# Two residual convolution layers on one core: first tiles of layer 1 postponed, the statistics' last stage behind the third product

## The edit

In DVE's order of stages the stage `late1` moves from between the second and third product of the second half-step to behind the third. The tiles of layer 1 that were split at the end of an image's layer 0 (both in the second half-step) are now split one step later, together with that step's own two: in each half-step one before and one after layer 0's tile, on ScalarE and GpSimd alike. The scaled tile of layer 1 gets two buffers. The other parts of the kernel, the router among them, are unchanged.

```diff
@@ -94,7 +94,7 @@
         seams = [[sb(f"seams{k}_{j}", [P, QU + 1, 2, WP], F16) for j in range(2)] for k in range(2)]
         rw = [None] + [sb(f"rw{m}", [P, QT, W]) for m in range(1, N_OPS)]
         base = [sb(f"base{t}", [P, QT, W]) for t in range(2)]
-        scaled = [sb(f"scaled{k}", [P, QT, W]) for k in range(2)]
+        scaled = [[sb("scaled0_0", [P, QT, W])], [sb(f"scaled1_{j}", [P, QT, W]) for j in range(2)]]
         w_v1 = sb("w_v1", [P, 3, 2, 2 * C], F16)
         w_l1 = sb("w_l1", [P, 3, 2, 2 * C], F16)
         w_v2 = sb("w_v2", [P, 3, 2, 2 * C], F16)
@@ -286,13 +286,17 @@
             return s // NU - 1 if s % NU == 0 and 0 < s <= G else None
 
 
-        def split1_tiles(s, t):
-
-            if not has(s - LAG + SPLIT1):
+        def tile_of(s, tile):
+
+            return s - LAG + SPLIT1 + tile // TU, tile % TU
+
+        def split1_tiles(s, t, early):
+
+            if not has(s - LAG + SPLIT1) or out0_event(s) is not None:
                 return ()
-            if out0_event(s) is None:
-                return (t,)
-            return ((), range(TU))[t]
+            if out0_event(s - 1) is not None:
+                return ((-TU, 1 - TU), (0, 1))[t][0 if early else 1:][:1]
+            return () if early else (t,)
 
 
         @block.sync
@@ -652,7 +656,7 @@
                 order = (("residual", "router", "sum", "router", "router", "router", "router", "sum", "early", "product",
                           "product", "product", "late", "x"),
                          ("residual", "sum", "router", "router", "router", "router", "router", "router", "sum",
-                          "product", "mid1", "product", "late1", "product", "x"))
+                          "product", "mid1", "product", "product", "late1", "x"))
                 for t in range(TU):
                     k = s * TU + t
                     streams = dict(sum=sum_stages(k - 1), residual=residual(k - LAG * TU - 1),
@@ -695,8 +699,9 @@
                 act.wait_ge(coef_ready[layer], n + 1)
                 if layer == 0:
                     act.wait_ge(x_in[g % X_LOADS], x_count(g))
-                need(act, lo_ready[layer], j)
-                nc.scalar.activation(scaled[layer][:], src, ACT.Identity, bias=c[:, 3:4],
+                slots = len(scaled[layer])
+                need(act, lo_ready[layer], j - slots + 1)
+                nc.scalar.activation(scaled[layer][j % slots][:], src, ACT.Identity, bias=c[:, 3:4],
                                      scale=c[:, 2:3]).then_inc(scaled_ready[layer], 1)
                 old = g - NORM_UNITS
                 if has(old):
@@ -709,9 +714,9 @@
                 nc.scalar.activation(norm[layer][:, norm_q(u, t), HI, PADW:PADW + W], src, ACT.Identity,
                                      bias=c[:, 3:4], scale=c[:, 2:3]).then_inc(hi_ready[layer], 1)
 
-            def split1(s, t):
-                for tile in split1_tiles(s, t):
-                    split_tile(1, s - LAG + SPLIT1, tile)
+            def split1(s, t, early):
+                for tile in split1_tiles(s, t, early):
+                    split_tile(1, *tile_of(s, tile))
 
             def exps(g):
                 act.wait_ge(exp_in, g + 1)
@@ -760,6 +765,7 @@
                         hidden(x_event(s, 2))
                     if t == 1 and has(s + 1) and out0_event(s) is None:
                         weights_row(s + 1)
+                    split1(s, t, True)
                     if has(s + SPLIT0):
                         split_tile(0, s + SPLIT0, t)
                     if t == 0 and has(s + 2):
@@ -768,7 +774,7 @@
                         stats_root(1, out0_event(s))
                         if has(s + 1):
                             weights_row(s + 1)
-                    split1(s, t)
+                    split1(s, t, False)
 
             stats_root(0, 0)
             hidden(0)
@@ -785,7 +791,7 @@
                 dst = norm[layer][:, norm_q(place(g)[1], t), :, PADW:PADW + W]
                 pool.wait_ge(scaled_ready[layer], j + 1)
                 pool.wait_ge(hi_ready[layer], j + 1)
-                nc.gpsimd.tensor_tensor(dst[:, :, LO, :], scaled[layer][:], dst[:, :, HI, :],
+                nc.gpsimd.tensor_tensor(dst[:, :, LO, :], scaled[layer][j % len(scaled[layer])][:], dst[:, :, HI, :],
                                         ALU.subtract).then_inc(lo_ready[layer], 1)
 
             def add_weighted(k):
@@ -799,12 +805,14 @@
 
             def step(s):
                 for t in range(TU):
+                    for tile in split1_tiles(s, t, True):
+                        low_part(1, *tile_of(s, tile))
                     if has(s + SPLIT0):
                         low_part(0, s + SPLIT0, t)
                     if has(s):
                         add_weighted(s * TU + t)
-                    for tile in split1_tiles(s, t):
-                        low_part(1, s - LAG + SPLIT1, tile)
+                    for tile in split1_tiles(s, t, False):
+                        low_part(1, *tile_of(s, tile))
 
             for s in range(FIRST_STEP, LAST_STEP + 1):
                 step(s)
```

## The program it belongs to

```python
def _gn(v, G=16, eps=1e-5):
    ...                      # mean and variance over (C // G, H, W) of each image
def layer0(x, ...):          # x is normalised
    g = jnp.mean(x, axis=(2, 3))
    glog = jax.nn.relu(g @ gw1.T + gb1) @ gw2.T + gb2
    logits = glog[:, :, None, None] + einsum('bchw,nc->bnhw', x, sw) + sb
    w = softmax(logits)      # best two of four kept and made to sum to 1, for each pixel
    out = x * w[:, 0:1]
    out = out + conv3x3(x, k1, kb1) * w[:, 1:2]
    out = out + conv3x3_dilated2(x, k2, kb2) * w[:, 2:3]
    out = out + avgpool3x3(x) * w[:, 3:4]
x = x + layer0(_gn(x), ...)
x = x + conv3x3(_gn(x), weight) + bias
```

## Baseline

| what | value |
|---|---|
| time, median of 3 runs | 4469.33 us (4464.28 to 4480.06) |
| profiled execution, own time | 4469.92 us |
| its span | 4468.1 us |
| PE busy | 4226.2 us (95%) |
| DVE busy | 3563.1 us (80%) |
| ACT busy | 2822.7 us (63%) |
| POOL busy | 2402.9 us (54%) |
| mean granted clock of TensorE | 0.986 |

### One profiled run, no edit

The page is one execution under the profiler, slowest core; times in us unless marked ns, Lnnn a source line. Parts: engine busy times, 40 slices in busy tenths (PEclk is TensorE's granted clock), DMA queues, the critical chain, the costliest instruction groups (busy, mean ns, idle before and its releaser), DMA issues.

```text
span 4468.1 us, 186852 instructions
## 1 busy us (share of the span) xinstructions
PE 4226.2 (95%) x77504; PEld 2051.6 (46%) x77504; DVE 3563.1 (80%) x7923; ACT 2822.7 (63%) x4719; POOL 2402.9 (54%) x2052
## 2 busy tenths in 40 slices
PE   3889999999999999999999998999999999999996
PEld 1434444444454444444444444444444444444442
DVE  7788888888888878888888887888888888887762
ACT  3556666666666656666666665666666666666654
POOL 2445555555555555555555554555555555555542
PEclk9989999999999999999999999999999999999999
DMA  6658989899898988989989997998989999997866
GB/s 190 147 140 213 246 236 242 239 249 247 230 242 234 247 230 231 242 228 251 238 232 244 239 241 211 249 241 234 249 236 251 242 238 244 240 234 204 219 162 177
DMA packets 350622, 1017.36 MB, mean 228 GB/s; under 512 B 74576, under 2 KB 93264, under 8 KB 349776
## 3 DMA queue, kind: packets, MB, share of 16 engines
q1 hardware_dynamic: 349776, 1005.33, 85.3%
HBM read 257.41 MB, written 134.22 MB: 88 GB/s over the span
## 4 chain that ended last, share of the span: by engine, by line
PE 78%; DVE 12%; issue 4%; POOL 2%; DMA 1%; ACT 1%; SPq 1%; DVEq 0%; ACTq 0%; POOLq 0%
PE p_l L886 20%; PE p_v L886 20%; PE p_dil L896 18%; PE p_pool L906 13%; PE p_w L877 3%; PE p_misc L857 3%; DMA seams<-norm 1%; POOL base L798 1%; PE p_misc L866 1%; DVE image L578 1%; DVE rw L611 1%; DVE bst L584 1%; DVE p_v L605 1%; DVE rw L617 1%; POOL base L795 1%
## 5 line engine op out<-in xcount | busy, mean ns | idle before, releaser
L788 POOL TENSOR_TENSOR norm<-scaled,norm 128x512 f16<-128x512 f32 x1024 | 1122.2, 1096 | 1730.5 <-ACT norm L709 1730.5
L746 ACT ACTIVATE rw<-p_w 128x512 f32<-128x512 f32 x1024 | 555.3, 594 | 1425.1 <-PE p_pool L877 1425.1
L886 PE MATMUL p_l<-norm,w_l 128*32 128x512 f16 x9216 | 1101.0, 382 | 39.4 <-DVE image L594 20.9
L886 PE MATMUL p_v<-seams,w_v 128*32 128x512 f16 x9216 | 1129.7, 389 | 6.5 <-issue 6.5
L886 PE MATMUL p_v<-norm,w_v 128*32 128x512 f16 x9216 | 1128.7, 389 | 7.0 <-issue 7.0
L896 PE MATMUL p_dil<-dil_wins,w_v 128*32 128x512 f16 x18432 | 1097.8, 379 | 9.1 <-issue 8.9
L886 PE MATMUL p_l<-seams,w_l 128*32 128x512 f16 x9216 | 1104.5, 381 | 1.4 <-issue 1.4
L699 ACT ACTIVATE scaled<-image,coef 128x512 f32<-128x512 f32 x1024 | 839.6, 820 | 108.0 <-POOL norm L788 69.7
L709 ACT ACTIVATE norm<-image,coef 128x512 f16<-128x512 f32 x1024 | 833.9, 814 | 4.1 <-DMA seams<-norm 3.8
L795 POOL TENSOR_TENSOR base<-base,rw 128x512 f32<-128x512 f32 x512 | 655.8, 1281 | 223.4 <-DVE rw L611 217.8
L906 PE MATMUL p_pool<-norm,w_pool 128*32 128x512 f16 x6144 | 756.7, 380 | 12.4 <-ACT rw L746 12.0
(11 more groups left out here) (87 smaller groups left out, 5156.7 us busy)
## 6 DMA issues: line engine op xcount, KB each, us to landing
seams<-norm SPq DMA_DIRECT2D x832, 325.0 KB, 6.2
dil_wins<-norm SPq DMA_DIRECT2D x1856, 130.0 KB, 3.6
image<-in_x SPq DMA_DIRECT2D x256, 512.0 KB, 6.1
out_y<-image SPq DMA_DIRECT2D x256, 512.0 KB, 4.2
xs<-in_x SPq DMA_DIRECT2D x468, 256.0 KB, 7.1
seams<-norm SPq DMA_DIRECT2D x192, 260.0 KB, 4.8
dil_wins<-norm SPq DMA_DIRECT2D x192, 97.5 KB, 2.9
seams<-norm SPq DMA_DIRECT2D x192, 65.0 KB, 4.6
```

The source lines that it names most:

```text
L746: nc.scalar.activation(rw[m][:], spread_bank(m)[:], ACT.Copy, scale=UNSCALE[m]).then_inc(rw_ready, 1)
L788: nc.gpsimd.tensor_tensor(dst[:, :, LO, :], scaled[layer][:], dst[:, :, HI, :], ALU.subtract).then_inc(lo_ready[layer], 1)
L886: last = mm(dst[b * C:b * C + C, :, :], weights[:, kw, wp, tap * C:tap * C + C], rows, start=m == 0, stop=m == len(todo) - 1)
```

## Timing with the edit

Change in run time: +1.5%.

The changed kernel took 4537.62 us (median, 4531.14 to 4550.80) beside 4469.84 us for the kernel before: ratio 1.0153, 95% interval 1.0122 to 1.0184. It is slower by 68 us. The profiled execution took 4532.85 us, its span is 4531.1 us, 63.0 us more than before.

The account below looks back on a forecast made before the run. TensorE was taken to bound the kernel; about 43 us at image ends plus some 8 for the chain of x, less some 8 for DVE's late start, gave about 43 us less: 4426 us, range 4406 to 4454.

Parts of the forecast that it names:

- TensorE is the bound: Whole kernel: TensorE is busy 4226 of 4468 us, so only its idle time and low-clock stretches can be won.
- TensorE's wait for the third product moves the time: Between 500 and 2700 us, 20.2 us of TensorE's waits are for DVE's third product, 16 times.
- the third product would come earlier at an image's end: End of an image's layer 0: with the chain behind it, the third product could start near 1950.2 instead of 1952.40.
- TensorE's next spread would not stand for it: End of an image's layer 0: TensorE's next spread stands 1.95 us for the third product; this wait should go.
- the step that took 2.0 us of waiting and 1.7 us of slow clock as won: End of an image's layer 0: about 2.0 us of waiting and 1.7 us of slow clock should go per image.
- 11 or 12 of 15: Image ends counted as winning 3.7 us each, about 43 us; some others lie at a loop's turn.
- The term for that return: Half-step after the moved chain: DVE starts late, its next third product holds TensorE about 0.5 us per image, some 8 us back.
- the four tiles crowd one step of ScalarE and GpSimd: Step after layer 0's end: four layer 1 tiles crowd ScalarE and GpSimd, which have room; no cost was counted.
- For the chain of x 0.5 us per image was counted as won: Other step of an image with a moved chain: something like 0.8 us won, summed as 15 times 0.5, some 8 us.
- The sentence on the other side: Strongest contrary case: wait and slow clock return half a step later, layer 1's seam copies land late; about 4485 us; slower 0.05.
- Its seam copies: In the contrary case, layer 1's seam copies, released later, land about 1 us late in each of 15 images.
- what was said of ScalarE: ScalarE no longer stands for the chain's coefficients, because layer 1's first tiles are postponed by a step.

## Looking back

### Why the prediction was wrong

It forecast 4426 us, 43 us less; measured were 4537.62 us, 68 us more (ratio 1.0153, interval 1.0122 to 1.0184).

The main cause of the loss is a slow pace that keeps itself up. In it every step takes 17.0 us instead of 16.0 to 16.1, since in each half-step a router operation of DVE that reads two SBUF tensors starts behind a GpSimd operation and takes 1.1 to 1.2 us instead of about 0.29. The late DVE delays its third product, TensorE's next spread and ScalarE's copies wait for it, ScalarE's split and GpSimd's low part follow them, and so the low part meets the router again. Five of the changed kernel's images ran so and were 47 us longer, of 63 us over images 2 to 15; 43 of the 47 us lie in the steps of the slow pace. With the router's two additions rewritten as one reduction of a single tensor, slow steps (over 16.7 us, of 112 in the middle of the images) fell from 56 to 21, beside 18 in the kernel before, and the time to 4465.5 us, level with 4465.5 us for the kernel before; 12 us of that fall lie in the first image, where the edit helps by itself. Where that reduction started 0.16 us behind a GpSimd operation it still took 0.6 us, and the step 16.1 us. Most of the rest of the loss is the chain of x, the statistics of the next image's input, behind the third product: the step that holds it went from 17.3 to 19.4 us, and putting that chain back alone brought 17.3 us again and some 20 us of the time.

Point by point:

- That TensorE is the bound held at the normal pace; in the slow pace DVE sets the step. That TensorE's wait for the third product moves the time held: it grew by 64.2 us over the span, the time by 63.0. With the chain moved alone, though, the time grew by 44 us while that wait fell.
- That the third product would come earlier at an image's end held, and so did that TensorE's next spread would not stand for it. But the step that took 2.0 us of waiting and 1.7 us of slow clock as won failed: the step at the end of an image's layer 0 lasts 20.0 us before and after. The wait that was to go stood, at 1.7 us or more, at 9 of 14 image ends and not at 11 or 12 of 15. The wait came back a half-step later, 2.86 us or longer in 10 of 14 images, and the clock fell to 0.63 and 0.52 behind it.
- The term for that return was 0.5 us, set down without a working; it measured 2.86 us. Two operations of the router now ran beside the low parts of the postponed tiles and took 1.38 and 1.42 us, where they took 0.69 and 0.56 before; that makes 1.55 us of the 2.86, an estimate by difference. With the chain's small operations rewritten so that they read one SBUF tensor each, the chain took 1.6 us instead of 2.7, the wait was gone in 13 of 14 images and the step fell to 16.5 us. So the move as such was not hopeless; DVE's waits for GpSimd took its gain. How much of the 3.5 us that rewriting would have won in the old order was not measured.
- That the four tiles crowd one step of ScalarE and GpSimd, "which have room for them", was the step that failed most: it put their cost at nothing. GpSimd had room (busy 54% of the span), but while it works, DVE's operations with two SBUF tensors wait. Without the move of the chain, the postponed tiles alone took 4514.4 us beside 4473.0, with 62 slow steps.
- For the chain of x 0.5 us per image was counted as won (0.8 was named ahead of the sum); it lost 1.2. Between the products it used some 0.5 us in which DVE waited for TensorE; behind them three of its operations instead of two ran beside GpSimd, and it took 4.6 us instead of 3.4.
- The sentence on the other side had the first half right (the wait returns half a step later, slow clock included). Its seam copies did not come late: TensorE waited 16.3 us for them in all, 16.8 before.
- Putting the tiles off did what was said of ScalarE: its waits for the coefficients fell from 38.4 to 1.3 us. Without it, moving the chain alone made TensorE's pooled convolution wait 64.2 us for ScalarE, and the kernel took 4517.3 us beside 4473.0.

What starts the slow pace in one image and not in the next is not shown. The postponed tiles open the way to it: the kernels with them have 52 to 71 slow steps unless the additions are rewritten, the two without them 18 and 19. That a few tenths of a microsecond decide is likely, since a router addition that began 0.1 to 0.2 us behind a low part took 1.18 us (59 times in the changed kernel) and one that began at most 0.05 us ahead of it 0.28 us (9 times). It fits the wide spread of the kernel with one buffer for layer 1's scaled tile (4493.5 to 4543.2 us).

### What to carry to other kernels

With DVE at 80% and its order fixed, moving a chain behind the operation that held TensorE only moved the wait here, until the chain's operations no longer waited for GpSimd. So count DVE's slack before the next such operation from the timeline, including what the neighbours will run at the new moment. Before crowding work onto GpSimd, list the DVE operations that read two SBUF tensors and may fall beside it, and write them with one tensor where that can be done, looking in the trace whether the new form waits too. When a change costs a steady amount in some images and nothing in others, plot the length of each step: two paces, each steady, can point to a loop that holds itself, and taking one link out of it tests that.

### What the runs showed of the hardware

A DVE operation of one element per partition is not cheap next to GpSimd: one of the chain's products (L494, 32 times in the changed kernel) took 0.16 us with GpSimd idle and 1.07 us on the mean of the 30 cases where GpSimd was running at its start. The router's two additions took 0.288 us with GpSimd idle at their start and 1.17 us with it running (73 of 512). The reduction of one tensor stayed at 0.59 us in the 10 of 256 cases where it started beside GpSimd, and the rewritten one-tensor forms of the chain at 0.2 to 0.3 us. One tensor is not always enough: the cast of the router's weights (L569 in the changed kernel) took 0.23 us with GpSimd idle and 1.06 us in the 9 of 256 cases with it running. The Trainium skill, "SBUF — State Buffer", section "Who interferes with whom", says that a DVE instruction with two SBUF inputs contends with a GpSimd instruction that reads SBUF, while one with at most one SBUF input, outside the two-port modes, does not. The Trainium skill, "SBUF — State Buffer", section "Summary: rules for kernel authors", says that with two SBUF inputs beside a reading GpSimd operation the second one to issue blocks until the first is done. The traces here agree where DVE started 0.1 us or more behind, with the numbers just given. Closer than that the recorded starts do not tell which one waits: of the chain's operations one (L481 in the changed kernel) began at most 0.05 us ahead of a GpSimd add 14 times and took 1.31 to 1.33 us each time, while 9 router additions that began as little ahead of a low part took 0.28 us and the low part 1.20 to 1.22 us instead of 1.09.
